# Six routing groups in place of five, with roots and choices taken at other places in the loop

### What does this kernel compute?

```python
def moe(x, router_w, router_b, W1, b1, W2, b2, W3, b3):
    logits = x @ router_w + router_b                # 8 experts
    topv, topi = jax.lax.top_k(logits, TOP_K)       # TOP_K = 2
    topw = jax.nn.softmax(topv, axis=-1)
    onehot = jax.nn.one_hot(topi, N_EXPERTS, dtype=x.dtype)
    comb = jnp.einsum('bsk,bske->bse', topw, onehot)
    h1 = jnp.einsum('bsd,edf->ebsf', x, W1) + b1[:, None, None, :]
    h2 = jnp.einsum('bsd,edf->ebsf', x, W2) + b2[:, None, None, :]
    h = h2 * jax.nn.silu(h1)
    eo = jnp.einsum('ebsf,efd->ebsd', h, W3) + b3[:, None, None, :]
    return jnp.einsum('bse,ebsd->bsd', comb, eo)
...
h = x + attention(rms_norm(x, norm1_w), Wq, Wk, Wv, Wo)
h = h + moe(rms_norm(h, norm2_w), router_w, router_b, W1, b1, W2, b2, W3, b3)
```

### What does the change do?

The group borders go from five groups (2, 7, 8, 9, 9 tiles) to six (2, 3, 5, 8, 8, 9). The root of the next group stands at a fixed tile, `ROOT_AT`, instead of four tiles before the end of the current group. The second choice follows the first in the same loop step, and the steps after it come one or two loop steps earlier on VectorE, ScalarE and TensorE.

```diff
-GROUPS = ((0, 2), (2, 9), (9, 17), (17, 26), (26, 35))
+GROUPS = ((0, 2), (2, 5), (5, 10), (10, 18), (18, 26), (26, 35))
+ROOT_AT = (0, 2, 6, 12, 18)
...
                 for n, (lo, hi) in enumerate(GROUPS[:-1]):
-                    if k == hi + 5:
+                    if k == hi + 4:
                         places(n)
...
                 for n, (lo, hi) in enumerate(GROUPS[:-1]):
+                    if k == hi + 4:
+                        weights(n)
                     if k == hi + 5:
-                        weights(n)
-                    if k == hi + 6:
                         numbers(n)
                     for i in range(lo, hi):
-                        if k == hi + 5 + (i - lo) // 2:
+                        if k == hi + 4 + (i - lo) // 2:
                             c_copy(i)
...
                 for i in range(lo, hi):
-                    if i == max(lo, hi - 4) and n + 1 < len(GROUPS):
+                    if n + 1 < len(GROUPS) and i == ROOT_AT[n]:
                         scale(n + 1)
                     pool.wait_ge(c_img, i + 1)
...
                     if k == hi + 3:
                         choose(n, 0)
+                        choose(n, 1)
                     if k == hi + 4:
-                        choose(n, 1)
-                    if k == hi + 5:
+                        place(n)
                         weigh(n)
-                    if k == hi + 6:
-                        place(n)
                         total(n)
                     for i in range(lo, hi):
-                        if k == hi + 4 + (i - lo) // 2:
+                        if k == hi + 3 + (i - lo) // 2:
                             c_norm(i)
```

More of the change, by code:

```diff
@@ L1233, in _ @@
                 for i in range(lo, hi):
-                    if n == len(GROUPS) - 1 or hi + 5 + (i - lo) // 2 >= NT + 2:
+                    if n == len(GROUPS) - 1 or hi + 4 + (i - lo) // 2 >= NT + 2:
                         c_copy(i)
@@ L1770, in _ @@
                 for i in range(lo, hi):
-                    if n == last or hi + 4 + (i - lo) // 2 >= NT + 2:
+                    if n == last or hi + 3 + (i - lo) // 2 >= NT + 2:
                         c_norm(i)
```

### Where does the old version spend its time?

How to read it: one execution, slowest core, us unless ns; L and a number is a source line. 1 busy time by engine, 2 the same in 40 slices (tenths; PEclk the granted TensorE clock), 3 DMA queues, 4 the chain that set the end, 5 groups by cost and what they waited for, 6 DMA issues and landing times.

```text
span 1657.8 us, 33832 instructions
## 1 busy us (share of the span) xinstructions
PE 1399.6 (84%) x9820; PEld 1229.4 (74%) x9820; DVE 1260.6 (76%) x2540; ACT 919.7 (55%) x2505; POOL 481.4 (29%) x628
## 2 busy tenths in 40 slices
PE   6777776676369999996723999999999999999996
PEld 4444443333158988885623999999999999999996
DVE  0479999999768788774653878878878878878885
ACT  1223223322146666663533777777777777777774
POOL 1125554445400000001673222322322322322322
PEclk9889876666579999997966999999999999999998
DMA  4477865556211111113538677676776777777772
GB/s 155 109 181 202 208 140 131 121 122 147 62 35 36 33 37 31 35 26 107 184 121 262 191 227 222 196 231 217 197 232 215 197 233 214 198 236 211 198 238 43
DMA packets 172706, 256.05 MB, mean 154 GB/s; under 512 B 26462, under 2 KB 124652, under 8 KB 172524
## 3 DMA queue, kind: packets, MB, share of 16 engines
q1 hardware_dynamic: 157196, 235.15, 47.6%
q0 software_dynamic: 15456, 20.27, 7.6%
HBM read 202.31 MB, written 53.06 MB: 154 GB/s over the span
## 4 chain that ended last, share of the span: by engine, by line
PE 58%; DVE 20%; POOL 6%; issue 5%; DMA 5%; SPq 4%; ACT 1%; POOLq 0%; DVEq 0%; ACTq 0%
PE bank L957 29%; PE bank L982 15%; DVE mem L1499 4%; DVE mem L1501 3%; DVE mem L1478 3%; DVE sc L1480 3%; POOL xs_d L1392 3%; SPq L516 2%; PE bank L646 2%; PE bank L768 2%; DMA a_d<-mem 1%; PE bank L788 1%; PE bank L747 1%; PE bank L949 1%; SPq L509 1%
## 5 line engine op out<-in xcount | busy, mean ns | idle before, releaser
L957 PE MATMUL bank<-xmh,w12h 128*128 128x256 f32 x1344 | 381.7, 284 | 1.4 <-DVE xml L1797 1.4
L957 PE MATMUL bank<-xmh,w12l 128*128 128x256 f32 x1344 | 381.6, 284 | 0.0
L957 PE MATMUL bank<-xml,w12h 128*128 128x256 f32 x1344 | 381.4, 284 | 0.0
L1415 POOL DMA_INDIRECT out_rows<-mem,idm x84 | 142.0, 1691 | 446.8 <-ACT mem L1274 402.3
L957 PEld LDWEIGHTS bank<-xmh,w12h 128*128 128x128 f32 x1344 | 259.1, 193 | 1.8 <-DVE xml L1797 1.8
L1816 DVE SCALAR_TENSOR_TENSOR mem<-bank,mem 128x256 f32<-128x256 f32 x336 | 161.8, 482 | 129.0 <-ACT mem L1245 129.0
L957 PEld LDWEIGHTS bank<-xml,w12h 128*128 128x128 f32 x1344 | 259.1, 193 | 0.0
L957 PEld LDWEIGHTS bank<-xmh,w12l 128*128 128x128 f32 x1344 | 259.0, 193 | 0.0
L1245 ACT ACTIVATE mem<-bank,mem 128x256 f32<-128x256 f32 x336 | 158.6, 472 | 172.4 <-PE bank L957 154.8
L1797 DVE TENSOR_TENSOR w12l<-w,w12h 128x512 fp32r<-128x512 f32 x336 | 218.0, 691 | 24.8 <-ACT w12h L1262 24.8
L1262 ACT CAST w12h<-w 128x512 fp32r<-128x512 f32 x336 | 191.5, 622 | 29.0 <-DMA w<-in_w 29.0
(11 more groups left out here) (183 smaller groups left out, 2834.9 us busy)
## 6 DMA issues: line engine op xcount, KB each, us to landing
w<-in_w SPq DMA_DIRECT2D x84, 1024.0 KB, 6.9
w3s<-in_w SPq DMA_DIRECT2D x42, 1024.0 KB, 5.3
mem<-qkv_d SPq DMA_DIRECT2D x34, 768.0 KB, 8.9
qkv_d<-mem SPq DMA_DIRECT2D x70, 192.0 KB, 2.7
mem<-xs_d SPq DMA_DIRECT2D x42, 258.0 KB, 3.2
mem<-in_xp SPq DMA_DIRECT2D x19, 384.0 KB
mem<-in_b SPq DMA_DIRECT2D x42, 128.0 KB, 5.1
us_d<-mem SPq DMA_DIRECT2D x35, 128.0 KB, 2.4
```

The source lines that it names most:

```text
L957: last = pe.matmul(ps, w[c], x[c], start=(q == 0), stop=(q == len(parts) - 1))
L1415: nc.gpsimd.indirect_dma_start(out=out_f[:, :], out_offset=bass.IndirectOffsetOnAxis(ap=idm[s][m][:], axis=0), in_=ym[s][:, m], in_offset= ...
```

### How fast was the old version?

| What | Before |
|---|---|
| Median time of 3 runs | 1659.02 us |
| Profiled execution: its own time | 1659.88 us |
| Profiled execution: span | 1657.8 us |
| TensorE, VectorE, ScalarE, GpSimd busy | 84%, 76%, 55%, 29% of the span |
| First and last indirect store into `xs_d` issued | 780.82 us, 885.99 us |
| Idle time of GpSimd before tile 2's first store | 8.22 us |
| VectorE waiting for roots (`lg` on `rms`) | 12.5 us in 3 waits, the longest 10.8 us |
| VectorE's residual add of the first and the last tile | 761.23 us, 840.87 us |

### Did it help?

New time over old: 1.003, so close to no change.

The changed kernel takes 1663.61 us (median of 20 runs, 1660.02 to 1669.19); the kernel before took 1659.13 us beside it (20 runs, 1656.16 to 1663.63). The ratio is 1.003, 95% interval [1.0021, 1.0038]: 4.5 us slower by the medians, 3.5 to 6.3 us by the interval. The profiled execution has a span of 1661.2 us, 3.4 us more than before; single executions spread over 7.5 us before and 9.2 us after, so the pair of profiles shows where the time goes better than how much it is.

What follows compares the result with a forecast made beforehand. GpSimd's last stores, held at tile 18 until the last square, were taken to bound the routing stage: 2.3 us later, plus 3 us for a longer loop, together +5 us. Predicted 1664 us, range 1655 to 1669.

Steps and rivals of the forecast that it cites:

- The floor at the last square: Routing stage: GpSimd stands at tile 18 until all squares complete (841.87 us), then issues 34 stores; end 2.3 us later.
- The longer loop: Projection loop: a sixth group's some 25 short VectorE steps and packed loop steps add 3 us until the last square.
- GpSimd's waits would be mostly filled: GpSimd in the routing stage: stores start some 4 us sooner and most of the 8.22 us idle before tile 2 is filled.
- The way to the other side: Projection loop: VectorE no longer waits for roots, squares complete at 835, end about 4.5 us earlier, 1654.5 us; chance of faster 0.18.

### Why was the prediction right?

The forecast was 1664 us, slower; the median came out at 1663.6 us, against 1659.1 us before. **The main cause of the outcome:** taking both choices of a group in one loop step (the packing) and adding a sixth group together make the projection loop 4.6 us longer. The last square ends 85.2 us after the routing stage's first residual add, before 80.6. With the packing alone the square ended at 81.1 us and the kernel took 1659.4 us, with the groups alone 80.7 us and 1658.4 us, against 1658.7 us before: neither part is slow by itself.

That lateness reaches the end of the kernel over two hand-overs to GpSimd: the last group's root, now ahead of tile 18, must wait for that last square, and a group's places reach GpSimd 1.7 to 3.0 us after they are ready, since ScalarE's cast of them stands behind the next tile's square. With both hand-overs loosened (cast earlier, root at tile 22) and the loop still 4.0 us longer, the kernel took 1660.8 us against 1659.6 for the one before, ratio 1.0005 [0.9994, 1.0016]. With the root at tile 22 alone it took 1663.6 us against 1658.7, with the earlier cast alone 1662.3 us against 1659.6, [0.9999, 1.002]. So the later root alone brings nothing and the earlier cast some 1.8 us by the medians; its trace shows no sooner last store, and how the cost divides between the two hand-overs stays open.

- **The floor at the last square: right for the issue, not as a price in time.** The forecast said that GpSimd, ahead of its work, would stand at tile 18 until the squares of all 35 tiles are complete, then issue 34 stores, and that this alone costs 2.3 us. It stood there 3.49 us; from the end of the last square (846.88 us) to the next store it was 2.6 us, and 33 steps to the last issue took 43.5 us (forecast 2.3 and 44.1). But in the old kernel with the last root alone moved there, GpSimd stood 2.03 us for the squares and issued the last store 3.1 us later in the stage, and the time was 1657.9 us against 1658.7, [0.9987, 1.0007]: the landing gave it back.
- **The longer loop: right in its sign, too small.** The forecast gave 3 us more until the last square; it was 5.0 us (4.6 counted from the stage's start). It reckoned with the new group's VectorE work and named the packing beside it without a price. Measured, the sixth group is 3.4 us more work on VectorE and the packing 4 to 6.5 us more waiting for TensorE; either alone is absorbed, and only both overrun the slack.
- **The landing of the last store: the term that was missing.** The sum stopped at the issue and took it that the kernel would end as much later. Issue moved by 6.95 us, landing by 3.3 us, because the earlier last choice starts the expert weights' loads sooner and the last stores find the DMA engines less busy (landing 3.13 us after issue, 6.82 before). A loop 2 us longer than estimated and a landing 3.7 us shorter partly cancelled. That the time came out within 0.4 us of the forecast is luck.
- **GpSimd's waits would be mostly filled: wrong.** The forecast said that the small second group and the earlier choices start the stores 4 us sooner and fill most of the 8.22 us ahead of tile 2. The stores start 2.0 us sooner, and GpSimd's waits sum to 16.8 us over five places. It came to tile 18 at 843.6 us, not at 830 to 838. The step that failed is that a choice made sooner on VectorE is a place that GpSimd has sooner: ScalarE's order of work lay between. With the packing in the five old groups, too, GpSimd waited 7.47 us in place of 8.22. Nor would sooner places have filled the waits: with the cast put early they sum to 19.6 us, 16.7 of them ahead of roots that wait for squares, so GpSimd then waits for the loop.
- **The way to the other side, a shorter loop without waits for roots:** those waits did go, but only 1.8 us of them had lain in the loop (the longest, 10.8 us, came after it), and VectorE waited 5.8 us more for TensorE.

### What carries over to other kernels?

When work is made sooner on one in-order engine, look in the queue of the next engine for what stands ahead of the hand-over: a cast placed behind an unrelated wait gave back 3 us that VectorE had won. A step that needs all of the data, put early in an engine's queue, holds all that stands behind it until the loop that feeds it is done (0.9 to 6.7 us in the kernels here where GpSimd stood at it); what that costs has to be timed, as moving this step alone changed the time of neither kernel. Two changes that each fit into an engine's slack need not fit together. And a stage's last store is judged by its landing, not its issue: what starts beside it can take or return several microseconds.

### What did the runs show that was not expected?

The last indirect store lands 2.4 to 3.1 us after its issue in the four kernels where the weights' loads are over or nearly so, and 5.9 to 6.8 us in the four where they still run (DMA share near 1). Profiles of kernels with the same work ahead of the routing stage reach it up to 3.6 us apart (first residual add at 759.85 to 763.43 us), more than most of the effects here, so stage times had to be counted from that add. And in the changed kernel, at four of TensorE's five stalls for a choice (2.0 to 3.3 us each) the granted clock fell to 0.50 at the end of the stall and stayed there for 3 to 7 us, and behind one of them the projection took 1.91 us in place of 1.03; over the loop the granted clock is 0.89 in place of 0.97. How much of the longer loop that makes was not separated.
